# Score products of two heads issued in turn, value products in twos, rotary halves exchanged by DMA, neighbour scores from one product

### What is the reference?

```python
x = x + masked_attention(layernorm(x))      # MASKED: softmax over keys k >= q
x = x + ffn0(layernorm(x))
x = x + rbf_attention(layernorm(x))         # RBF: exp(-sigma * |k - q|^2), no softmax
x = x + ffn0(layernorm(x))
x = x + relative_attention(layernorm(x))    # REL, below
x = x + ffn1(layernorm(x))
x = x + rotary_attention(layernorm(x))      # ROPE, below
x = x + ffn1(layernorm(x))

# REL: r holds the sin and cos of each relative position
term1 = einsum('bhqd,bhkd->bhqk', Q, K); term2 = einsum('bhqd,kd->bhqk', Q, r)
term3 = einsum('hd,bhkd->bhk', u, K)[:, :, None, :]; term4 = einsum('hd,kd->hk', v, r)[None, :, None, :]
scores = (term1 + term3 + _rel_shift(term2 + term4)) / sqrt(8)   # the shift leaves entry (q, q+1) without r
out = einsum('bhqk,bhkd->bqhd', softmax(scores), V)

# ROPE: q and k are rotated, the two halves of a head's channels against each other
x1, x2 = x[..., :d // 2], x[..., d // 2:]
rope = concatenate((x1 * cos - x2 * sin, x1 * sin + x2 * cos), axis=-1)
```

### What does the change do?

In MASKED rounds 1 to 61 the kq and qk products are issued alternately, tile by tile and mask by mask. Rounds with 16 kq units multiply the values two units at a time, not four. The channels with exchanged halves, which REL needs of q and ROPE of q and k, are no longer projected with exchanged weights; DMA copies them between partitions of `proj`. REL's scores of each query with the next key came from four further fills (q and k with tokens on the rows), a product on GpSimd and a sum on VectorE; now GpSimd multiplies the projected q by the projected k of the next token, and one fill of eight products with a 0/1 matrix of heads (128x16) sums the channels of each head. In REL the splits of K and Q are now ahead of the rotations.

```diff
 def lag(rd):
...
-    return {u + 5: [u, u + 1, u + 2, u + 3] for u in range(0, n, 4)}
+    return {5: [0, 1], 6: [2, 3], **{u + 4: [u, u + 1] for u in range(4, n, 2)}}
...
-PROJ = [2, 2, 3, 4]
+PROJ = [2, 2, 2, 2]
...
-POOL_OPS = [8, 1 + 12, 6 + 16 + 1 + 1, 6 + 8]
+POOL_OPS = [8, 1 + 12, 6 + 16 + 1, 6 + 8]
+SWAPS = [0, 0, D, 2 * D]
...
+                    if s in (REL, ROPE):
+                        yield AT["swap", j, i]
+                        sp.wait_ge(s_pc, FILL["fill", j, i, "pr", 2 * PROJ[s] - 1] + 1)
+                        for dst, src in (((3, 2),) if s == REL else ((2, 1), (3, 0))):
+                            for d in range(D):
+                                sp.dma_start(proj[d:P:D, dst], proj[(d + D // 2) % D:P:D, src]).then_inc(s_sw, 16)
...
+            def unit_both(rd, u):
...
+                for i in range(max(len(rd.kq[u]), len(rd.qk[u]))):
+                    if i < len(rd.kq[u]):
...
+                        mm = pe.matmul(scores[:, at * P:(at + nt) * P], keys[ROW:ROW + BASE + 3, n % SLOTS, kt * P:(kt + 1) * P],
+                                       qs[ROW:ROW + BASE + 3, n % SLOTS, q0 * P:(q0 + nt) * P], start=i == 0, stop=end and not hidden)
...
+                    if i == 0 and item >= 3:
+                        pe.wait_ge(s_sm, item - 2)
+                    if i < len(rd.qk[u]):
...
+                        mm = pe.matmul(tops[:, to * P:(to + mt) * P], qs_m[0:BASE, m % SLOTS, qt * P:(qt + 1) * P],
+                                       keys_m[0:BASE, m % SLOTS, k0 * P:(k0 + mt) * P], start=i == 0, stop=end_m and not hidden_m)
...
+                    for h in range(2):
+                        if i < len(rd.kq[u]) and hidden:
+                            mm = pe.matmul(scores[:, c:c + P], halves[high, h], hide_kq[high, h], start=False, stop=end and h == 1)
...
+                        if i < len(rd.qk[u]) and hidden_m:
+                            mm = pe.matmul(tops[:, cm:cm + P], halves[low, h], hide_qk[low, h], start=False, stop=end_m and h == 1)
...
-                    ws = {0: [wq[:, 0], wk[:, 0]], 1: [wq[:, 1], wk[:, 1]], 2: [wq[:, 2], wqp[:, 0], wk[:, 2]],
-                          3: [wq[:, 3], wqp[:, 1], wk[:, 3], wkp[:, :]]}[s]
+                    ws = {0: [wq[:, 0], wk[:, 0]], 1: [wq[:, 1], wk[:, 1]], 2: [wq[:, 2], wk[:, 2]], 3: [wq[:, 3], wk[:, 3]]}[s]
...
-                        for w, z, shift in ((wq, "zq", 0), (wk, "zk", 1)):
-                            for h in range(2):
-                                name = ("fill", j, i, z, h)
-                                yield AT[name]
-                                filled(name)
-                                for t in range(4):
-                                    c = (4 * h + t) * P + shift
-                                    mm = pe.matmul(pm[:, t * P:(t + 1) * P], xnT[:, c:c + P], w[:, s], start=True, stop=True)
-                                mm.then_inc(s_pf, 1)
+                        name = ("fill", j, i, "zs", 0)
+                        yield AT[name]
+                        filled(name)
+                        pe.wait_ge(s_pl, pool_ops_to(i) + 9)
+                        for t in range(NT):
+                            mm = pe.matmul(pm[:, t * H:(t + 1) * H], proj[:, 1, t * P:(t + 1) * P], heads_of[:, :],
+                                           start=True, stop=True)
+                        mm.then_inc(s_pf, 1)
...
-                    if u < len(rd.kq):
-                        unit_kq(rd, u)
-                    if u < len(rd.qk):
-                        unit_qk(rd, u)
+                    if 0 < rd.n < HEADS - 2:
+                        unit_both(rd, u)
+                    else:
+                        if u < len(rd.kq):
+                            unit_kq(rd, u)
+                        if u < len(rd.qk):
+                            unit_qk(rd, u)
...
-                        for h in range(2):
-                            yield AT["take", j, i, "zk", h]
-                            act.wait_ge(s_pf, FILL["fill", j, i, "zk", h] + 1)
-                            nc.scalar.activation(den[:, h * HALF:(h + 1) * HALF], pm[:, :], ACT.Copy).then_inc(s_pc, 1)
...
-                        yield AT["zsum", j, i]
-                        dve.wait_ge(s_pl, pool_ops_to(i) + 23)
-                        dve.tensor_reduce(zsc[:, b].rearrange("p t h -> p (t h)"), oT[:, :].rearrange("p (n d) -> p n d", d=D),
-                                          AX.X, ALU.add).then_inc(s_zr, 1)
+                        yield AT["take", j, i, "zs", 0]
+                        dve.wait_ge(s_pf, FILL["fill", j, i, "zs", 0] + 1)
+                        dve.tensor_tensor(zsc[:, b], pm[:, 0:NT * H].rearrange("p (t h) -> p t h", t=NT),
+                                          zmask[:, :].unsqueeze(2).to_broadcast([P, NT, H]), ALU.add).then_inc(s_pc, 1)
...
+                        step(pool.tensor_tensor(Q[:, 0:T - 1], Q[:, 0:T - 1], K[:, 1:T], ALU.mult))
```

More of the change, by code:

```diff
@@ L177 @@
 SPLIT_US = (1.1, 2.25, 1.1, 2.25)
-OP_US = {MASKED: SPLIT_US * 2, RBF: (1.3,) + SPLIT_US * 2 + (0.7, 1.2, 0.7, 1.2), REL: ((2.5,) * 3 + SPLIT_US) * 2 + SPLIT_US * 2 + (2.5, 0.6),
+OP_US = {MASKED: SPLIT_US * 2, RBF: (1.3,) + SPLIT_US * 2 + (0.7, 1.2, 0.7, 1.2), REL: SPLIT_US * 2 + (2.4,) + ((2.5,) * 3 + SPLIT_US) * 2,
          ROPE: (2.5,) * 6 + SPLIT_US * 2}
-GROUPS = {MASKED: (3, 7), RBF: (4, 8, 12), REL: (6, 13, 17, 21), ROPE: (9, 13)}
+GROUPS = {MASKED: (3, 7), RBF: (4, 8, 12), REL: (3, 7, 15, 22), ROPE: (9, 13)}
 def interval_of(f):
@@ L253, in lay @@
                 ready = self.bank((j, i, "pr", n), 0) + 1
-                if n == 3:
-                    early = ready
             for h in range(2):
@@ L261, in lay @@
         if i < INTERVALS:
-            self.rest_of_start(j, i, early if i // B == REL else ready)
+            self.rest_of_start(j, i, ready)
         for f in late:
@@ L289, in rest_of_start @@
             summed = self.bank((j, i, "nm", 0), self.later(ready, 4.0)) + 1
-        if s == REL:
-            for n in range(4):
-                tokens = self.bank((j, i, ("zq", "zk")[n // 2], n % 2), 0) + 1
+        at["swap", j, i] = ready
+        if s == ROPE:
+            ready = self.later(ready, 5.0)
         tick = ready
@@ L296, in rest_of_start @@
                 tick = max(tick, summed)
[L297 to L301, removed]
             tick = self.pool(("pool", j, "op", i, n), tick, us)
+            if s == REL and n == 8:
+                self.bank((j, i, "zs", 0), tick + 1)
             if n in GROUPS[s]:
@@ L350, in records_to, with swaps_to @@
     return 16 * sum(STORES[k // B] for k in range(i + 1))
+def swaps_to(i):
+    return 16 * sum(SWAPS[k // B] for k in range(i + 1))
 def pool_ops_to(i):
@@ L402, in build @@
         xn = sb("xn", [P, NT, C])
-        xnT = sb("xnT", [P, T + 1])
+        xnT = sb("xnT", [P, T])
         proj = sb("proj", [P, 4, T])
@@ L424, in build @@
         zmask = sb("zmask", [P, NT])
-        urow = sb("urow", [P, C])
         wq = sb("wq", [P, STAGES, C])
-        wqp = sb("wqp", [P, 2, C])
         wk = sb("wk", [P, STAGES, C])
-        wkp = sb("wkp", [P, C])
+        heads_of = sb("heads_of", [P, H])
         wv = sb("wv", [P, STAGES, C])
@@ L485, in build @@
         s_rec = sem("s_rec")
-        s_zr = sem("s_zr")
+        s_sw = sem("s_sw")
         s_tab = sem("s_tab")
@@ L522, in view @@
             return values[:, (n // H) % 2, 0:H * HCOLS].rearrange("p (h t e) -> p t h e", t=NT, e=VCOLS)
-        PROJECTED = {0: [[(1, 0)], [(0, 1)]], 1: [[(0, 2)], [(2, 3)]], 2: [[(1, 4), (2, 5)], [(3, 6)], [(0, None)]],
-                     3: [[(1, 7)], [(2, 9)], [(0, 8)], [(3, 10)]]}
+        PROJECTED = {0: [[(1, 0)], [(0, 1)]], 1: [[(0, 2)], [(2, 3)]], 2: [[(1, 4), (2, 5)], [(0, None)]],
+                     3: [[(1, 7)], [(0, 8)]]}
         def xn_before_start(i):
@@ L633, in starts @@
                             sp.dma_start(tables[:, n], k["tables"][4 + n]).then_inc(s_tab, 16)
+                    if s in (REL, ROPE):
[4 more added lines that the diff above has]
+                                sp.dma_start(proj[d:P:D, dst], proj[(d + D // 2) % D:P:D, src]).then_inc(s_sw, 16)
                     groups = {MASKED: [(4, records_k, 0, KPARTS6), (8, records_q, 1, QPARTS6)],
                               RBF: [(5, records_k, 0, KPARTS6), (9, records_q, 1, QPARTS6)],
-                              REL: [(7, records_r, 2, QPARTS6), (14, records_h, 3, QPARTS6),
-                                    (18, records_k, 0, KPARTS6), (22, records_q, 1, QPARTS6)],
+                              REL: [(4, records_k, 0, KPARTS6), (8, records_q, 1, QPARTS6),
+                                    (16, records_r, 2, QPARTS6), (23, records_h, 3, QPARTS6)],
                               ROPE: [(10, records_k, 0, KPARTS6), (14, records_q, 1, QPARTS6)]}[s]
@@ L663, in finishes @@
                         sp.wait_ge(s_pf, FILL["fill", interval_of(f - 1), f - 1, "wo", 1] + 1)
```

(73 more changed lines are left out.)

### What did one profiled run look like?

How to read it: one execution, slowest core, us unless ns; L and a number is a source line. 1 busy time by engine, 2 the same in 40 slices (tenths; PEclk the granted TensorE clock), 3 DMA queues, 4 the chain that set the end, 5 groups by cost and what they waited for, 6 DMA issues and landing times.

```text
span 2991.9 us, 106514 instructions
## 1 busy us (share of the span) xinstructions
PE 2779.5 (93%) x43980; PEld 1722.2 (58%) x44112; DVE 2076.9 (69%) x4755; ACT 2135.0 (71%) x3793; POOL 753.8 (25%) x1369
## 2 busy tenths in 40 slices
PE   4999999999999999999999999899988898888885
PEld 2677676755555556666666666566544444444443
DVE  3887787731221247777787777777789989889893
ACT  1676666789999986666666666566677777777773
POOL 3212222331312424401611440140032140231101
PEclk9999999999999999999999999999999999999997
DMA  5323232343323342311321231221113221132211
GB/s 173 96 78 112 79 110 74 111 137 94 114 80 118 96 134 63 114 47 52 103 66 47 69 110 47 68 76 56 37 53 94 61 80 57 55 94 60 75 52 31
DMA packets 195708, 244.78 MB, mean 82 GB/s; under 512 B 47044, under 2 KB 113220, under 8 KB 195224
## 3 DMA queue, kind: packets, MB, share of 16 engines
q1 hardware_dynamic: 195224, 237.96, 27.0%
HBM read 133.77 MB, written 100.14 MB: 78 GB/s over the span
## 4 chain that ended last, share of the span: by engine, by line
PE 74%; DVE 14%; ACT 4%; issue 4%; SPq 1%; DMA 1%; POOL 1%; ACTq 0%; DVEq 0%; POOLq 0%
PE ppv L909 30%; DVE mx L1166 9%; PE ring L821 8%; PE ring L810 6%; PE ring L859 5%; PE ring L794 5%; PE pm L941 3%; ACT probs L1043 3%; PE ring L866 3%; PE ring L826 2%; PE ring L850 2%; DVE seen L1161 1%; PE ring L871 1%; PE pm L986 1%; PE pm L995 1%
## 5 line engine op out<-in xcount | busy, mean ns | idle before, releaser
L1043 ACT ACTIVATE probs<-ring 128x512 f32<-128x512 f32 (+1 forms) x3280 | 1986.4, 697 | 787.8 <-PE ring L821 348.6
L1166 DVE TENSOR_REDUCE mx<-ring 128x1 f32<-128x512 f32 (+2 forms) x2112 | 1291.7, 649 | 287.0 <-PE ring L866 117.0
L909 PE MATMUL ppv<-probs,values 128*32 128x128 f32 x30208 | 1102.2, 277 | 5.6 <-DVE osb L1175 2.7
L909 PEld LDWEIGHTS ppv<-probs,values 128*32 128x32 f32 x30208 | 808.5, 110 | 245.3 <-issue 130.3
L866 PE MATMUL ring<-kst,qst 48*128 48x512 bf16 (+3 forms) x1792 | 563.1, 365 | 39.7 <-DMA kst<-records_k 20.6
L821 PE MATMUL ring<-qst,kst 51*128 51x512 bf16 (+4 forms) x1824 | 538.5, 362 | 37.0 <-ACT probs L1043 31.5
L1161 DVE CUSTOM_DVE_ANT_0 seen<-ring,low_seen 128x512 f32<-128x512 f32 x576 | 393.2, 683 | 138.1 <-PE ring L859 137.5
L1401 POOL CAST mparts<-mall 128x8 bf16<-128x8 f32 x192 | 36.7, 191 | 1310.2 <-DVE mall L1184 1303.1
L821 PEld LDWEIGHTS ring<-qst,kst 51*128 51x128 bf16 (+1 forms) x1824 | 137.3, 94 | 276.8 <-ACT probs L1043 171.6
L859 PE MATMUL ring<-kst,qst 112*128 112x512 bf16 (+3 forms) x768 | 251.0, 327 | 0.9 <-DVE mx L1166 0.9
L810 PE MATMUL ring<-qst,kst 115*128 115x512 bf16 (+3 forms) x768 | 250.6, 326 | 0.1
(11 more groups left out here) (143 smaller groups left out, 2687.2 us busy)
## 6 DMA issues: line engine op xcount, KB each, us to landing
qst<-records_q SPq DMA_DIRECT2D x448, 96.0 KB
heads_out<-osb SPq DMA_DIRECT2D x256, 128.0 KB, 1.9
kst<-records_k SPq DMA_DIRECT2D x320, 96.0 KB
records_k<-parts SPq DMA_DIRECT2D x96, 256.0 KB, 3.3
records_q<-parts SPq DMA_DIRECT2D x96, 256.0 KB, 3.5
kst<-records_k SPq DMA_DIRECT2D x128, 102.0 KB
oT<-heads_out SPq DMA_DIRECT2D x64, 128.0 KB, 2.7
den<-inverses SPq DMA_DIRECT2D x48, 128.0 KB, 2.6
```

What stands on the lines that cost most here:

```text
L909: mm = pe.matmul(ppv[32 * g:32 * g + 32, c:c + P], values[:, (n // H) % 2, v:v + 32], src[:, at * P:(at + 1) * P], start=u == 0 and qt < 4 ...
L1043: nc.scalar.activation(probs_of(rd.n, u), src, ACT.Exp, scale=1.0 if rd.s == RBF else SCALE).then_inc(s_exp, 1)
L1166: ins = dve.tensor_reduce(mx[:, slot, to:to + 1], bank[:, at * P:(at + nt) * P], AX.X, ALU.max)
```

### How long did it take before?

| what | value |
|---|---|
| median of 3 runs | 3001.47 us (3000.57 to 3001.97) |
| profiled execution: its own time, its span | 2993.65 us, 2991.9 us |
| busy, share of the span | PE 93%, PEld 58%, DVE 69%, ACT 71%, POOL 25% |
| chain that ended last | PE 74%, DVE 14%, ACT 4%, issue 4% |
| 100 to 580 us (MASKED, 480 us) | PE 471.35, DVE 382.25, ACT 328.83, granted clock 1.00 |
| 640 to 1150 us (RBF, 510 us) | PE 505.45, DVE 153.41, ACT 463.33, granted clock 1.00 |
| 1250 to 2250 us (REL, 1000 us) | PE 961.96, DVE 779.39, ACT 656.35, granted clock 0.99 |
| 2320 to 2950 us (ROPE, 630 us) | PE 556.78, DVE 544.09, ACT 482.14, granted clock 0.99 |

### Did it help?

Change in run time: -2.8%.

The kernel after takes 2918.76 us (median of 4 runs, 2915.31 to 2921.19); the kernel before took 3001.72 us beside it. The ratio is 0.9721, 95% interval 0.9704 to 0.9738, so 83 us less. The profiled execution took 2915.31 us (span 2913.2 us, 78.7 us less than the span before).

The account below looks back on a forecast made before the run. TensorE was taken to bound MASKED, RBF and REL; in ROPE VectorE's maxima stop where TensorE is late. Savings of 27 + 25 + 23 = 75 us, reduced to 68 us, gave 2933 us, range 2893 to 2975 us.

Parts of the forecast that it names:

- MASKED: Units of two masked tiles: products issued in turn start together, 0.45 us a round of at most 0.75, 27 us over 61 rounds.
- Values in twos: ROPE, after the turn of the maxima: VectorE's 0.42 us idle time mostly goes, 0.4 us in 62 rounds, 25 us.
- the 43.3 us that the maxima idle in 33 rounds: ROPE: all idle time before the maxima in 33 rounds, read as a sign that not much more could be gained.
- Fills (projection products into the one bank `pm`) up to the end of REL: REL: net 3.7 us a batch, four times 15 us, new fill at 1.5 us; one ROPE batch counted fully, 3.4 us.
- Fills in ROPE: ROPE loses four fills a batch, 3.4 us at 0.86 us each; the three batches beside its own rounds count half.
- The deduction: Whole kernel: a little taken off the 75 us sum for waits that move elsewhere, leaving 68 us.
- The way to a slower kernel: ROPE: four more score/value changes a round at 0.2 to 0.4 us cost 50 to 100 us, about 3030 us; slower 0.07.

### Why was the prediction right?

The forecast was 2933 us, within 2893 to 2975; measured were 2918.76 us. The main cause of the 83 us is that TensorE had stood between the other engines and their next scores in three places, and each lost some of that: in units with masked tiles, where the product on the lower rows started 0.25 us behind the one on the upper rows; behind the turn of the maxima in ROPE, where VectorE idled 0.42 us a round; and at every projection product, 0.86 us each in REL and 1.06 us in ROPE. VectorE's idle time before its maxima in ROPE fell from 79.1 to 53.9 us. Each part put alone on the kernel before showed its share in its own stages: masked products in turn 22.7 us, fewer projections 30.6 us, values in twos 18.7 us. Their sum is 72 us of the 78.7 us by which the trace of the kernel with all three is shorter. That the forecast came so near is in part luck: values in twos brought 6.3 us less than it said, fewer fills in ROPE 7.8 us more, and these two nearly cancel.

**MASKED: right.** The prediction read 0.25 us between the two products of a unit with two masked tiles, three such units a round, and took 0.45 us of the possible 0.75, 27 us in all. The median round fell from 7.47 to 7.02 us and the stage by 25.2 us. That VectorE would not follow in full was right too: in the second unit behind the turn of the maxima (the transposition of a head's maxima), TensorE now stands for 0.30 us until VectorE has freed a bank.

**Values in twos: right mechanism, somewhat too large.** It said that four units of values behind the turn of the maxima hold TensorE for 1.08 us, that VectorE idles 0.42 us for it, and that 0.4 us a round, 25 us, would go. With values in twos alone ROPE fell by 18.7 us, as the idle time there halves to 0.20 us and does not vanish. That this place matters most was shown by moving only the turn by a slot, with values still in fours: VectorE's idle time behind it went to nothing and ROPE fell by 16.9 us. That is less than 0.42 us a round, since TensorE then became what the stage waits for (the maxima had 9% of the chain in ROPE, and 46% with values in twos alone). With all else as in the changed kernel, fours and the moved turn kept 27.0 of ROPE's 34.0 us. It also took the 43.3 us that the maxima idle in 33 rounds as a sign that not much more was to be had. They are 1.3 us a round, three times the 0.42 us, and fewer fills took a part of that rest.

**Fills (projection products into the one bank `pm`) up to the end of REL: right.** It said 15 us for REL's batches and 3.4 us for the first of ROPE, 18 us; measured were 17.0 us from the last heads of RBF to the end of REL. The new fill of eight short products takes 1.85 us of busy time (3.7 us in two), not the 1.5 us estimated, and this changed little.

**Fills in ROPE: too small.** The step that missed took 0.86 us for a fill, as it is in REL, and counted those beside ROPE's own rounds half, 5 us in all. A fill of ROPE in the kernel before, and the scores behind it:

```profile
2213.80 1.13 PE L941 MATMUL pm<-xnT,wkp 128*128 128x512 f32 x2
2214.86 0.39 PE L821 MATMUL ring<-qst,kst 51*128 51x512 bf16 x1
```

It keeps the next scores away for 1.06 us, so four take 4.2 us, not 3.4. With only the projections removed ROPE fell by 12.8 us: 3.2, 3.7 and 4.2 us for the three batches of heads that had projections beside them, well over half even in the first two, where the granted clock was as before (0.99 and 0.98). The last 1.6 us fell in heads without projections, where the clock alone can be the reason (granted 1.00 against 0.99). The idle time of the maxima fell by 11.3 us (79.1 to 67.8). Why a fill costs nearly its whole length, though three banks can hold scores for VectorE, stays open. That it comes on top of a long batch of values can't be all of the reason: with values in twos on both sides, the second 16 heads of ROPE still fell by 4.3 us with the projections' removal, at a granted clock of 0.99 in both traces, against 3.7 us with values in fours.

**The deduction: not called for.** The prediction took 7 us off its sum of 75 us for waits that would move. The spans differ by 78.7 us, 4 us more than the sum: 7.8 us more from the fills in ROPE, 6.3 us less from the values in twos, 1.8 us less in MASKED, 1 us less from the fills up to the end of REL, 2.6 us more in ROPE than the two parts brought alone (within what the clock can make), and 2.4 us at the start and the end of the kernel, which it had not counted. So 11 of the 15 us between forecast and result are this deduction and those 4 us. The other 4 us are between spans (78.7 us) and medians (83 us): the profiled execution was 8.1 us below the median in the kernel before and 3.4 us in the kernel after. The longer executions of the kernel before are those with a lower granted clock (0.983 or less: 3002.61 us and up; 0.987 or more: 2998.18 us at most).

**The way to a slower kernel did not come.** The rival said that more changes between scores and values would cost 0.2 to 0.4 us each. They do cost TensorE: 32 value products kept the next scores away for 1.01 us (2500.41 to 2501.42 us before), 16 do for 0.58 us (2847.09 to 2847.67 us after), so a change more costs 0.15 us, and in ROPE the busy time of the value products rose from 271.7 to 320.5 us for about the same number. TensorE had the room: their share of the chain that ended last in ROPE fell from 24% to 13%, and that of the maxima rose from 24% to 50%.

### What carries over to other kernels?

Where one engine feeds two others, look for the place at which its longest uninterrupted burst follows a point where the feed has run dry; moving that point by one slot brought nearly what splitting every burst did (16.9 and 18.7 us), for one changed number. Then see what the chain goes over: one of the two left the feeding engine as the limit, the other did not. When products on different rows of the array are meant to overlap, issue them alternately: here one with three products ahead of it started at once and one with six 0.25 us late. Compare stages between marks that both traces have, such as one output copy a head, and compare the granted clock in them too: a fall of some 20 us in one profiled execution can hide a gain of 12 us, and 0.001 of the mean clock went with 2 us of this kernel's time.

### What did the runs show of the hardware?

TensorE looked past products that waited for their rows, but not far. In the kernel before, a unit with one masked tile is issued as one product on the upper rows, two masks on the same rows, then the product on the lower rows. The timeline of the kernel before shows that one start beside the first, ahead of both masks:

```profile
303.55 0.38 PE L821 MATMUL ring<-qst,kst 51*128 51x512 bf16 x1
...
303.55 0.38 PE L866 MATMUL ring<-kst,qst 48*128 48x512 bf16 x1
...
303.76 0.22 PE L826 MATMUL ring<-hide_kq,halves 64*128 64x128 bf16 x1
...
303.76 0.22 PE L871 MATMUL ring<-hide_qk,halves 64*128 64x128 bf16 x1
```

With two masked tiles (six products before it) it started 0.25 us late. Whether their number or their kind sets this was not tried. The Trainium skill, page "TensorE: Matmul & The Clock Gate", section "Part 2: What happens when you issue a matmul", has matmuls stay in program order and only weight loads pulled ahead. By the starts in this trace, matmuls on other rows went ahead too, and the measurement decides.

The granted clock fell at the end of RBF without a long idle time of TensorE. From 1100 to 1120 us it was 0.50 (1.2 GHz) in one trace (values in twos alone) and, as a mean of the two levels, 0.66 in another (turn moved alone); TensorE was busy for 18.5 of the 20 us ahead in both. In the second trace of the kernel before it was 0.91 from 1080 to 1100 us, and in the first 1.00 throughout, with TensorE busy for 18.5 and 18.6 us of those 20 us. Against that first trace the last 16 heads of RBF were 12.3, 5.9 and 1.5 us longer.
